# A two-stage kernel: three query chunks placed among the last key and value products, and another order of work between the attention stage and the expert tiles

## What was changed

Three query chunks of group 0 are issued among the last key sums (bank and slot numbers move with them). In the pipeline, VectorE's `shift_of` moves behind `normalise`. In the drain, the bias row of the down product leaves TensorE for all tiles (VectorE adds it, as it did from tile 10), the layer norms of the last two groups go from GpSimd to ScalarE, the expert table is made before the row table so that first weights are loaded ahead of rows, and TensorE's `project` of the last group and `ranks` of the last but one stand before the first expert tile. VectorE's order is rewoven. Its core:

```diff
-        TAB_A, TAB_B = 14, 16
+        TAB_E, TAB_A, TAB_B = 8, 14, 16
...
 
-        q_bank = [bank[0], bank[1], bank[2], bank[7]]
...
+
+            def load_weights(t):
                 reach(sp, hid_pre, t - WB + 1)
-                at = offset(sp, ENG.SP, e_tab, t, (E - 1) * FF)
+                at = offset(sp, ENG.SP, e_tab, t, (E - 1) * FF, TAB_E)
                 sp.dma_start(w1_slot[:, t % WB, :], w1_pieces[bass.ds(at, FF), :].rearrange("(p c) d -> p (c d)", c=FC)
                              ).then_inc(w1_loaded[t % WB], 16)
 
+            for t in range(4):
+                load_weights(t)
             for i in range(XR):
                 sp.wait_ge(scattered[i], 16 * GT * len(range(i, GA, XR)))
             for t in range(NA):
                 load_rows(t)
-
+                if 4 <= t + 2 < NA:
+                    load_weights(t + 2)
+
+            for t in (NA, NA + 1):
+                load_weights(t)
             for i in range(XR):
                 sp.wait_ge(scattered[i], 16 * GT * G // XR)
             sp.wait_ge(res_ready, G)
             for t in range(NA, NT):
                 load_rows(t)
+                if t + 2 < NT:
+                    load_weights(t + 2)
 
             sp.wait_ge(stored, 16 * NT)
 
...
                 g_.tensor_tensor(rstd[:, par, :], var_eps[:, par, :], minus_half[:, :], ALU.pow).then_inc(rstd_ready, 1)
 
-            def layer_norm(g):
-                par, ring = g % 2, g % XR
-                pool.wait_ge(shift_ready, g + 1)
-                pool.wait_ge(rstd_ready, g + 1)
-                for i in range(GT):
-                    last = g_.tensor_scalar(x1[:, ring, i, 0:D], res[:, par, i, :], rstd[:, par, i:i + 1], shift[:, par, i:i + 1],
-                                            ALU.mult, ALU.add)
-                last.then_inc(x1_ready, 1)
...
-            layer_norm(G - 2)
             scatter(G - 3, range(0, 2))
             token_numbers(G - 1)
             inverse_deviation(G - 1)
             scatter(G - 3, range(2, GT))
-            layer_norm(G - 1)
...
+            def q_chunk(g, k):
+                n = g * C + k
+                reach(pe, q_done, n - QB + 1)
+                if n in (1, 2):
+                    pe.wait_ge(k_done, T - 1)
+                    pe.wait_ge(v_ready, T - 1)
+                mm(q_bank[n % QB][:, :], ones_bf[:, :], share[:, :].to_broadcast([P, 512]), start=True, stop=False)
+                product(q_bank[n % QB], wq_part[:, :, k * P:(k + 1) * P], xT_all[:, :, g * 512:(g + 1) * 512],
+                        [(slice(0, 512), slice(0, 512))], start=False).then_inc(q_pre, 1)
+
             turn_group(0)
             other_weights()
             pe.wait_ge(pool_consts, 1)
             for u in range(UT + 3):
+                if u == UT + 2:
+                    q_chunk(0, 2)
                 if u > UB and u % UB == 2:
                     turn_kv(u // UB - 1)
                 if 0 <= u < UT:
@@ -665,18 +673,15 @@
                 if u % 2 == 0 and u // 2 + 1 < G:
                     turn_group(u // 2 + 1)
                 if 0 <= u - 1 < UT:
+                    if u == UT:
+                        q_chunk(0, 0)
                     add_kv(2 * u - 2)
                     if (u - 1) % UB:
                         add_pair_sum(u - 2)
+                    if u == UT:
+                        q_chunk(0, 1)
                     add_kv(2 * u - 1)
 
-
-            def q_chunk(g, k):
-                n = g * C + k
-                reach(pe, q_done, n - QB + 1)
-                mm(q_bank[n % QB][:, :], ones_bf[:, :], share[:, :].to_broadcast([P, 512]), start=True, stop=False)
-                product(q_bank[n % QB], wq_part[:, :, k * P:(k + 1) * P], xT_all[:, :, g * 512:(g + 1) * 512],
-                        [(slice(0, 512), slice(0, 512))], start=False).then_inc(q_pre, 1)
 
             def attend(g):
                 b = g * GT // TB
...
             def group_step(s):
-                if s < G:
...
-                if t not in BIASED_BY_DVE:
-                    mm(y_bank[t % 4][:, 0:D], ones_row[:, :], w2_sb[0:1, bass.ds(w_at[t] + FF, D)], start=True, stop=False)
                 for k in range(FC):
                     pe.wait_ge(hT_ready, FC * t + k + 1)
                     last = mm(y_bank[t % 4][:, 0:D], hT[:, t % 2, k * P:(k + 1) * P],
-                              w2_sb[:, bass.ds(w_at[t] + k * D, D)], start=(k == 0 and t in BIASED_BY_DVE), stop=(k == FC - 1))
+                              w2_sb[:, bass.ds(w_at[t] + k * D, D)], start=(k == 0), stop=(k == FC - 1))
                 last.then_inc(y_pre, 1)
 
             def tile_step(s):
@@ -779,24 +782,25 @@
 
             for s in range(G):
                 group_step(s)
-            pe.wait_ge(q_done, C * (G - 1) + 1)
+            pe.wait_ge(q_done, C * (G - 1) + 2)
             stay_awake(12, bank[0])
             project(G - 2)
             attend(G - 1)
             ranks(G - 3)
             stay_awake(12, bank[2])
+            project(G - 1)
+            stay_awake(4, bank[2])
+            ranks(G - 2)
             turn(0)
             weights_of(0)
             up(0)
-            project(G - 1)
             turn(1)
             weights_of(1)
             tile_step(0)
-            ranks(G - 2)
             tile_step(1)
+            ranks(G - 1)
             tile_step(2)
             tile_step(3)
-            ranks(G - 1)
             for s in range(4, NT):
                 tile_step(s)
...
 
+            def exp_q(g, k):
+                n = g * C + k
+                act.wait_ge(q_pre, n + 1)
+                reach(act, q_done, n - QB + 1)
+                if n in (0, 2, 3):
+                    act.wait_ge(k_done, (T - 2, 0, T - 1, T)[n])
+                a_.activation(qexp[:, (n + 2) % QB, :], q_bank[n % QB][:, :], ACT.Exp, bias=minus_one[:, :]).then_inc(q_exp, 1)
+
             keep_xT(0)
             act.wait_ge(w_feat_pre, 2)
             high_weights(wq_part, bank[5][:, :])
             act.wait_ge(wout_turned, 1)
             a_.copy(woutT[:, :], bank[4][:, 0:P]).then_inc(woutT_ready, 1)
             for u in range(UT + 2):
+                if u == UT + 1:
+                    exp_q(0, 0)
+                    exp_q(0, 1)
                 if u > UB and u % UB == 1:
                     keep_kvT(u // UB - 1)
...
 
-            def layer_norm(g):
+            def norm_tile(g, i):
                 par = g % 2
                 act.wait_ge(shift_ready, g + 1)
                 act.wait_ge(number_ready, g + 1)
+                last = a_.activation(x1[:, g % XR, i, 0:D], res[:, par, i, :], ACT.Identity,
+                                     bias=shift[:, par, i:i + 1], scale=rstd[:, par, i:i + 1])
+                if i == GT - 1:
+                    last.then_inc(x1_ready, 1)
+
+            def layer_norm(g):
                 for i in range(GT):
-                    last = a_.activation(x1[:, g % XR, i, 0:D], res[:, par, i, :], ACT.Identity,
-                                         bias=shift[:, par, i:i + 1], scale=rstd[:, par, i:i + 1])
-                last.then_inc(x1_ready, 1)
+                    norm_tile(g, i)
 
             def group_step(s):
...
+                if 0 < s < G:
                     exp_q(s, 0)
                     exp_q(s, 1)
+                if s < G:
+                    exp_q(s, 2)
                 if 0 <= s - 3 < G:
                     layer_norm(s - 3)
-                if s < G:
-                    exp_q(s, 2)
                 if 0 <= s - 1 < G:
                     inverse(s - 1)
                 if s < G:
@@ -923,10 +936,14 @@
             layer_norm(G - 3)
             inverse(G - 1)
             a_.preload_act_table_set("gelu_and_others")
+            layer_norm(G - 2)
             keep_rows(0)
             gelu(0)
             keep_rows(1)
-            for s in range(NT):
+            for s in range(GT):
+                tile_step(s)
+                norm_tile(G - 1, s)
+            for s in range(GT, NT):
                 tile_step(s)
 
...
             def q_features(g, k):
                 n = g * C + k
                 dve.wait_ge(q_exp, n + 1)
                 reach(dve, attn_pre, g - 1)
-                v.scalar_tensor_tensor(qfeat[:, g % 2, k, :], q_bank[n % QB][:, :], 1.0, qexp[:, n % QB, :],
+                v.scalar_tensor_tensor(qfeat[:, g % 2, k, :], q_bank[n % QB][:, :], 1.0, qexp[:, (n + 2) % QB, :],
                                        ALU.max, ALU.min).then_inc(q_done, 1)
+
+            q_features(0, 0)
+            q_features(0, 1)
+            keep_kv(B - 1)
 
...
                 attn, route, row = 0 <= s - 2 < G, 0 <= s - 3 < G, 0 <= s - 4 < G
                 if attn:
                     newton_first(s - 2)
-                if route:
-                    shift_of(s - 3)
                 if row:
                     row_numbers(s - 4)
                 if attn:
                     newton_second(s - 2)
-                if route:
-                    scale_scores(s - 3)
                 if row:
```

(165 more changed lines are left out.)

3 lines of the change are left out of this document (removed).

## What the kernel has to compute

```python
x = L0_attn_x                                          # (4, 1024, 128)
x = _layernorm(x + _L0_attn_ref(x, w_qkv, proj_matrix, w_out, b_out), axis=-1)
x = _layernorm(x + _L0_ffn_ref(x, wr, br, w1, b1, w2, b2), axis=-1)

# attention: 16 heads of 8, 32 features each, no softmax
q_proj = _elu1(jnp.einsum('bhnd,hdf->bhnf', q, proj_matrix))
k_proj = _elu1(jnp.einsum('bhnd,hdf->bhnf', k, proj_matrix))
kv = jnp.einsum('bhnf,bhnd->bhfd', k_proj, v)
attn = jnp.einsum('bhnf,bhfd->bhnd', q_proj, kv)
z = 1.0 / (jnp.einsum('bhnf,bhf->bhn', q_proj, k_sum) + 1e-08)
out = (attn * z[..., None]) ... @ w_out + b_out

# feed forward: 8 experts, each token goes to one
scores = jnp.einsum('bsh,he->bse', x, wr) + br
expert_id = jnp.argmax(scores, axis=-1)
h = jax.nn.gelu(x @ w1[e] + b1[e], approximate=False)   # 128 -> 512
y = h @ w2[e] + b2[e]                                   # 512 -> 128
```

## Baseline

| | us |
|---|---|
| median of 3 runs | 234.96 (234.77 to 235.1) |
| the profiled execution | 234.93 |
| its span in the trace | 233.2 |
| PE, DVE, ACT, POOL busy | 202.8, 154.7, 140.2, 133.4 |
| PE busy in 130 to 140 us, granted clock there | 7.21 of 10, 0.66 |
| DVE busy in 108 to 116 us (pipeline of groups) | 7.40 of 8 |
| PE busy in 170 to 200 us (expert tiles) | 30.0 of 30 |

### Profiler output for the unedited kernel

The page is one execution under the profiler, slowest core; times in us unless marked ns, Lnnn a source line. Parts: engine busy times, 40 slices in busy tenths (PEclk is TensorE's granted clock), DMA queues, the critical chain, the costliest instruction groups (busy, mean ns, idle before and its releaser), DMA issues.

```text
span 233.2 us, 5949 instructions
## 1 busy us (share of the span) xinstructions
PE 202.8 (87%) x1727; PEld 159.0 (68%) x1734; DVE 154.7 (66%) x530; ACT 140.2 (60%) x366; POOL 133.4 (57%) x171
## 2 busy tenths in 40 slices
PE   7989999999799998898888389899899999999700
PEld 2668888888555554545442279798799999999600
DVE  1577686877476999889989233247557677777720
ACT  3488887878477576866564045455466667666400
POOL 8329284646500104776768617655776588888770
PEclk9999999999999999999999679999999999999955
DMA  4899999999760000111011467650477678874100
GB/s 119 217 379 409 414 408 410 411 414 375 220 178 0 0 6 12 35 35 47 27 35 46 147 175 217 195 138 20 154 221 220 201 229 236 233 182 133 35 6 0
DMA packets 28416, 40.45 MB, mean 173 GB/s; under 512 B 3497, under 2 KB 18126, under 8 KB 28384
## 3 DMA queue, kind: packets, MB, share of 16 engines
q1 hardware_dynamic: 26112, 35.80, 47.5%
q0 software_dynamic: 2272, 4.27, 5.3%
HBM read 17.95 MB, written 22.56 MB: 174 GB/s over the span
## 4 chain that ended last, share of the span: by engine, by line
PE 55%; issue 13%; POOL 12%; DVE 8%; DMA 4%; ACT 4%; SPq 1%; POOLq 1%; DVEq 0%; ACTq 0%
PE pair L753 15%; PE pair L299 12%; PE pair L768 10%; POOL sorted_rows L504 9%; PE bank L615 4%; PE bank L768 4%; PE pair L746 2%; DMA x_all<-sorted_rows 1%; DVE qexp L969 1%; PE pair L585 1%; POOL rstd L476 1%; ACT qexp L829 1%; DMA w_slot<-in_L_ffn_w_dram 1%; PE bank L595 1%; PE pair L765 1%
## 5 line engine op out<-in xcount | busy, mean ns | idle before, releaser
L912 ACT ACTIVATE qfeat<-pair,w_sb 128x128 f32<-128x128 f32 x156 | 44.7, 368 | 29.1 <-PE pair L753 28.5
L753 PE MATMUL pair<-xsT,w_slot 128*128 128x128 f32 x312 | 42.4, 280 | 1.7 <-DMA w_slot<-in_L_ffn_w_dram 1.2
L504 POOL DMA_INDIRECT sorted_rows<-x,dest x32 | 33.4, 1043 | 17.1 <-DVE dest L1115 9.9
L753 PEld LDWEIGHTS pair<-xsT,w_slot 128*128 128x128 f32 x312 | 38.7, 195 | 2.4 <-issue 2.4
L299 PE MATMUL pair<-wkv_part,xT_all 128*128 128x256 f32 x192 | 33.8, 320 | 2.0 <-ACT vals L839 0.8
L299 PEld LDWEIGHTS pair<-wkv_part,xT_all 128*128 128x128 f32 x192 | 28.3, 188 | 5.5 <-issue 5.5
L768 PE MATMUL pair<-w_sb,qfeat 128*128 x232 | 31.5, 279 | 0.0
L534 POOL TENSOR_TENSOR ksum<-kfeat 128x512 f32<-128x512 f32 x12 | 16.5, 1372 | 24.9 <-DVE kfeat L978 24.9
L525 POOL DMA_INDIRECT out_dram<-x_all x26 | 26.3, 1010 | 7.0 <-issue 5.7
L768 PEld LDWEIGHTS pair<-w_sb,qfeat 128*128 128x128 f32 x232 | 28.2, 192 | 0.9
L476 POOL TENSOR_TENSOR rstd<-var_eps,minus_half 128x4 f32<-128x4 f32 x8 | 8.3, 1041 | 31.4 <-DVE var_eps L1051 31.4
(11 more groups left out here) (181 smaller groups left out, 405.8 us busy)
## 6 DMA issues: line engine op xcount, KB each, us to landing
sorted_rows<-pad_rows SPq DMA_DIRECT2D x11, 1584.0 KB, 22.9
w_slot<-in_L_ffn_w_dram SPq DMA_DIRECT2D x39, 256.0 KB, 3.1
x_all<-in_L_attn_x_dram SPq DMA_DIRECT2D x8, 256.0 KB, 5.4
w_sb<-in_L_ffn_w_dram SPq DMA_DIRECT2D x4, 512.0 KB, 14.0
x_all<-sorted_rows SPq DMA_DIRECT2D x26, 66.0 KB, 2.6
xs<-sorted_rows SPq DMA_DIRECT2D x13, 66.0 KB, 2.3
w_sb<-in_L_ffn_b_dram SPq DMA_DIRECT2D x1, 512.0 KB, 7.2
sorted_rows<-x,dest POOLq DMA_INDIRECT x32, 2.5
```

What stands on the lines that cost most here:

```text
L504: g_.indirect_dma_start(out=sorted_rows, out_offset=bass.IndirectOffsetOnAxis(ap=dest[:, ring, i:i + 1], axis=0), in_=x1[:, ring, i, :], i ...
L753: last = mm(h_bank[t % 2][:, k * P:(k + 1) * P], w1_slot[:, t % WB, k * P:(k + 1) * P], xsT[:, t % 2, :], start=True, stop=True)
L912: a_.activation(hT[:, t % 2, k * P:(k + 1) * P], h_bank[t % 2][:, k * P:(k + 1) * P], ACT.Gelu, bias=w2_sb[:, bass.ds(w_at[t] + (FF + D + ...
```

## Forecast, written ahead of the run

Bounds: a chain of engines at the turn to queries and in the drain, VectorE in the groups, TensorE in the tiles. 1.6 + 2.9 + 4 + 6.1 - 0.5 = 14.1 us, plus 1 for a stall: 219.8 us (216.3 to 224.5).

## Timing with the edit

Faster: a run takes 4.7% less time than it did.

| | us |
|---|---|
| before, median of 4 runs | 234.87 (234.72 to 235.1) |
| changed, median of 4 runs | 224.48 (222.36 to 228.12) |
| ratio | 0.9527, 95% interval 0.9461 to 0.9593 |
| changed again (a second set), median of 4 | 223.79 (222.68 to 225.86) |
| before, run beside the second set, median of 7 | 237.81 (234.82 to 240.83) |

Against 234.87 us the kernel became 10.4 us faster, or 11.1 by the second set. Both kernels spread: the four runs of the kernel before lie within 0.4 us of each other, but seven more of it, beside the second set, spread over 6 us; by lowest against lowest that second set gives 12.1 us. The first trace of the changed kernel was of its longest execution (228.12 us); the ratios leave out such disturbed ones, the medians do not.

The account below looks back on a forecast made before the run.

Parts of the forecast that it names:

- the bias row of the first ten expert tiles: First ten expert tiles: bias row 0.41 us, down product 1.09 instead of 0.89; 0.61 a tile, 6.1 us gained in all.
- The wait of VectorE for the reciprocal root: Pipeline of groups: VectorE waits 0.57 us a step for GpSimd's root before `shift_of`; five waits, 2.9 us, nearly all gained.
- The three early query chunks: Turn from keys to queries: chunks issued earlier gain 1.6 of 3.3 us, TensorE's own chunks being the next limit.
- the start of the drain: First up product and last projection: earlier weights and a projection made in idle time give about 4 us together.
- the work moved to ScalarE and VectorE: ScalarE's extra layer norms and VectorE's extra additions: a cost of perhaps 0.5 us.
- a stall before the fourteenth tile: Expert tiles: some of the stall before the fourteenth may go too, say 1 us gained.
- Slower by the clock: Drain: TensorE idles into low clock awaiting group 6's ranks, stays there thirteen tiles; about 25 us more, 244 us; slower 0.05.
- The fourteenth tile: Expert tiles: second table and last scatters must come sooner by as much, or tiles stop there; they do, narrowly.

## Afterwards

### Why the prediction was right, and where one term failed

The prediction gave 219.8 us (216.3 to 224.5); 224.48 was measured. The direction and three of its four gains were right; the time lies at the slow edge of the range, 0.02 us inside, because one gain hardly came. The first four runs of the changed kernel spread over 5.8 us (222.36 to 228.12), so that the median fell just inside the range is luck in part.

**The main cause of the gain is that TensorE no longer computes the bias row of the first ten expert tiles.** The prediction priced it at 0.61 us a tile, 6.1 us in all (0.41 for the row, 0.20 for the down product behind it). With that row alone put back on TensorE the changed kernel took 229.79 instead of 223.79 us: 6.0 us, more than half of the 10.4 to 11.1 gained. The tile's period in the trace is 1.90 us without the row and 2.51 with it. It counts in full because TensorE paces these tiles.

**The wait of VectorE for the reciprocal root** in each of five group steps was said to be worth 2.9 us. With only that order put back the kernel took 226.2 us, 2.4 more, and the step grew from 7.22 to 7.86 us in four steps, 2.6 us by the trace; the fifth wait lay behind the steps put back. Right in mechanism, and nearly in size.

**The three early query chunks** were said to bring 1.6 us of a gap of 3.3, since TensorE's own chunks come next. With them put back behind the sums the kernel took 225.1 us, 1.3 more (runs that overlap), and both the first attention and the last step of the groups came 1.6 us later in the trace. Right, and for the reason given: the second query feature still waits 1.12 us for its exp and chunk.

**The step that failed is the start of the drain**: "Earlier weights, and a projection made in the idle time before it, should give about 4 us together." The three parts above add up to 9.7 us when taken back one at a time. That leaves 0.7 to 1.4 us for everything else, by difference, not by a run of its own, where the prediction had 4 - 0.5 + 1 = 4.5 (4 for this step, 0.5 lost to the work moved to ScalarE and VectorE, 1 for a stall before the fourteenth tile). Counted from the same event on VectorE, the start of the reciprocals of group 6 (118.24 us before, 114.03 now), the first up product came 0.9 us earlier and the second, behind which the projection no longer stands in the way, 2.6 us earlier. Then the changed kernel lost more than that again: from the second to the fourth up product it took 8.59 us, and the kernel before 5.25. Three things lie behind this; the first two were tested, the third is read from the traces:

- The weights were not worth it. With them loaded beside their rows, as in the old order, the kernel took 223.14 us, no slower than the changed one on another chip (223.79). Four loads of 256 KB go out just ahead of the last scattered rows that the first tiles need, and these rows are asked for about 1 us later for it; and in the traces of these two kernels the first row turn waits neither for rows nor for weights, but for the ranks of group 6, which now stand ahead of it. (In two others with the early loads, the first trace of the changed kernel and the one with the bias row back, the first row turn waited 0.3 to 0.7 us for its rows.)
- The low clock moved onto the tiles. Before, TensorE stood idle for 3.8 us until its first rows came, and the clock was low (0.50) for about 6.8 us, over the first up product and the last projection (130.1 to 137.0 us, worked out from the windows of that trace). Now TensorE has spent the projection and its fillers by 125.6 us, waits 1.1 us for `onehot`, the mark that the ranks read, then 1.6 us for ScalarE, and the clock falls at about 129.6 us, for 6.8 us, and in this execution again at 139.9 us, for 3.4. With 18 unused products put into those gaps the clock stayed at 1.00 and the kernel took 221.74 us, 2.05 us below the changed kernel on another chip, and on the same chip 1.4 us below the variant with its weights loaded beside their rows (223.14).
- The last projection had covered something. It took 1.81 us between the first and the second up product, while ScalarE worked on the first gelu. With it gone, TensorE waits there instead: 1.55 us for `xsT`, ScalarE's copy of the turned rows, which stands behind the gelu in ScalarE's list. Work taken from between two links of a chain gives its time back only if nothing else fills the place. No run put the projection back, so what this cost stays open.

The idle time before, and the first and last window of its low clock, in the trace of the kernel before:

```profile
130.95 0.48 PE L746 MATMUL pair<-ident,xs 128*128 128x128 f32 x1 [3.77 <-DMA xs<-sorted_rows]
```

```profile
130.00:131.00 1.00, 0.05 (x1) 0.05 (x1) 0.00 (x0) 0.00 (x0) 0.82 (x2) 0.57 0.37 86
136.00:137.00 1.00, 0.70 (x4) 0.29 (x2) 0.47 (x1) 0.30 (x2) 0.00 (x0) 0.52 0.90 246
```

and TensorE's wait for ScalarE in the trace of the changed kernel:

```profile
130.37 0.45 PE L751 MATMUL pair<-ident,xs 128*128 128x128 f32 x1 [1.55 <-ACT xsT L915]
```

The Trainium skill, "TensorE: Matmul & The Clock Gate", section "HAM oscillation — how this bites in real kernels", describes something like it on another kernel: a wait for a transfer lets the clock drop and the piece of work after it starts at the low one. Here the clock fell after several waits for other engines, of at most 1.55 us. Otherwise the traces here agree: the clock is at 0.50 for about 10.2 us of the changed kernel's drain and at 1.00 throughout once the waits are filled. The same page of the Trainium skill, in its section "Terms", puts the price at the throttled time times the share of the clock that is withheld, which would be an estimate of 5.1 us for these 10.2 us. Trace against trace, the second to the sixth up product took 14.1 us in the changed kernel and 9.7 with the gaps filled, 4.4 us less. The medians show only 1.4 to 2.05: that trace is of the longest run of its set (225.86 us), a variant whose clock was low once for 6.8 us needed 12.4 us for the same stretch, and the unused products themselves delay the first up product by 0.5 us.

**Slower by the clock**, 244 us, was the prediction's strongest case against itself: TensorE waits for the ranks of group 6, idles into the lower clock, and stays there for thirteen tiles. The first half happened. The second did not: the clock came back after about 6.8 us, in the first trace after 10.2, with TensorE busy.

**The fourteenth tile** was said to get its rows just in time. It did in the second trace (no wait after 158 us), where the 0.89 us that TensorE waited for them before are gone, so the 1 us allowed for that stall came there; in the trace of the longest execution TensorE did wait for the rows of the two tiles behind it (0.28 and 0.86 us), and the later ones landed 4.41 us after their issue. "Narrowly" was right, and it is one place where executions of this kernel differ. The prediction's 0.5 us for ScalarE's extra layer norms and VectorE's additions was not tested apart.

### What to carry to other kernels

Where one engine paces a long row of equal pieces, a small operation in each piece is the surest gain: its price is its row in the trace, and what it adds to the operation behind it, times the count, and here 6.1 us forecast were 6.0 measured. Where a chain crosses engines, as at the start of the drain, ask for each thing moved away what will then fill its place, a wait for the next engine or a slower clock, before booking its time. And a transfer started early is worth something only if the later end was waiting for it, and if it doesn't go out just ahead of a transfer that matters more.

### What the runs showed of the hardware

A pattern of short gaps (1.37, 1.13, 0.40 and 1.55 us, with work between) was followed by the 1.2 GHz level just as the single gap of 3.8 us before; 18 unused products of 0.22 us, put into such gaps, kept 2.4 GHz through the whole drain. When the clock falls and for how long differs between executions, though TensorE's list is the same: the changed kernel's clock was low for 6.8 and 3.4 us in one trace and once for 10.2 us in the other, that of the variant with its weights beside their rows once for 6.8 us, that of the one with the old order in the group steps once for 3.4 us, after gaps of 1.37, 1.13, 0.40 and 1.56 us. The runs with the weights beside their rows, on another chip, were also closer together (222.6 to 223.95 us against 222.68 to 225.86).
